# The opening of a fused attention and gated FP4 kernel: as a stage of its own behind a barrier, or as steps in the lists of the first batches

**Trace summary.** The page is one execution under the profiler, slowest core; times in us unless marked ns, Lnnn a source line. Parts: engine busy times, 40 slices in busy tenths (PEclk is TensorE's granted clock), DMA queues, the critical chain, the costliest instruction groups (busy, mean ns, idle before and its releaser), DMA issues.

```text
span 2037.4 us, 41650 instructions
## 1 busy us (share of the span) xinstructions
PE 1852.7 (91%) x12508; PEld 1316.0 (65%) x12508; DVE 1611.7 (79%) x5186; ACT 900.0 (44%) x1814; POOL 1106.1 (54%) x788
## 2 busy tenths in 40 slices
PE   4745789999999999999999999999999999999996
PEld 1222356767676776767676767767676767677765
DVE  5863987888888888978888888889788888888752
ACT  0111345445453635454454536354544545364532
POOL 1223464746564665747465646657474656466471
PEclk7757899999999999999999999999999999999998
DMA  7204122323232222223232322232232323222110
GB/s 215 85 11 111 36 79 71 114 71 102 60 102 70 86 68 86 87 70 112 70 102 60 103 70 85 68 87 87 70 112 70 102 60 101 72 84 68 52 64 21
DMA packets 129139, 165.32 MB, mean 81 GB/s; under 512 B 9821, under 2 KB 90718, under 8 KB 129028
## 3 DMA queue, kind: packets, MB, share of 16 engines
q1 hardware_dynamic: 129034, 164.29, 28.0%
HBM read 127.85 MB, written 36.41 MB: 81 GB/s over the span
## 4 chain that ended last, share of the span: by engine, by line
PE 57%; DVE 13%; issue 12%; POOL 5%; ACT 2%; DMA 1%; DVEq 0%; ACTq 0%; POOLq 0%; SPq 0%
PE ps L692 10%; PE ps L683 10%; PE ps L635 8%; PE ps L542 4%; PE ps L650 4%; PE ps L563 3%; PE ps L665 3%; PE ps L595 3%; POOL Pr L1062 3%; PE ps L550 2%; PE ps L611 2%; PE ps L591 2%; DVE st L859 2%; DVE nmax L927 2%; POOL slot L1094 1%
## 5 line engine op out<-in xcount | busy, mean ns | idle before, releaser
L1062 POOL TENSOR_TENSOR Pr<-Pr,Tz 128x768 f32<-128x768 f32 (+2 forms) x384 | 478.2, 1274 | 251.6 <-ACT Pr L749 249.8
L927 DVE CUSTOM_DVE_ANT_0 ps<-ps,future 128x512 f32<-128x512 f32 (+3 forms) x1024 | 474.8, 517 | 50.1 <-issue 49.7
L749 ACT ACTIVATE Pr<-ps 128x384 f32<-128x384 f32 x512 | 243.3, 489 | 373.7 <-PE ps L595 371.0
L683 PE MATMUL ps<-catT,w 128*128 128x256 f32 x1024 | 237.3, 380 | 0.7 <-ACT catT L810 0.7
L563 PE MATMUL ps<-KS,QS 108*128 108x512 bf16 (+3 forms) x1024 | 220.6, 306 | 17.2 <-DVE nmax L927 11.4
L692 PE MATMUL ps<-w,gT 128*128 128x256 f32 x1024 | 233.0, 381 | 0.9 <-ACT gT L821 0.9
L740 ACT ACTIVATE ps<-ps 128x512 f32<-128x512 f32 x256 | 150.4, 587 | 147.9 <-PE ps L591 145.9
L957 DVE SCALAR_TENSOR_TENSOR Pr<-ps,Tz 128x512 f32<-128x512 f32 x256 | 175.2, 685 | 46.7 <-ACT ps L740 40.3
L692 PEld LDWEIGHTS ps<-w,gT 128*128 128x128 f32 x1024 | 190.9, 190 | 25.8 <-ACT gT L821 1.3
L683 PEld LDWEIGHTS ps<-catT,w 128*128 128x128 f32 x1024 | 189.7, 190 | 26.7 <-ACT catT L810 1.0
L635 PE MATMUL ps<-wgT,xqT 128*128 128x352 f32 x512 | 178.7, 472 | 3.6 <-DVE slot L994 2.9
(11 more groups left out here) (214 smaller groups left out, 3262.1 us busy)
## 6 DMA issues: line engine op xcount, KB each, us to landing
Tz<-kernel_rows SPq DMA_DIRECT2D x128, 512.0 KB, 3.8
KS<-k_parts SPq DMA_DIRECT2D x32, 384.0 KB
QS<-q_parts SPq DMA_DIRECT2D x64, 192.0 KB
hY<-in_x SPq DMA_DIRECT2D x20, 512.0 KB, 4.9
xn<-in_x SPq DMA_DIRECT2D x20, 512.0 KB, 3.5
out<-y SPq DMA_DIRECT2D x16, 512.0 KB, 3.0
q_parts<-q_sp SPq DMA_DIRECT2D x16, 384.0 KB, 2.8
k_parts<-k_sp SPq DMA_DIRECT2D x16, 384.0 KB, 2.4
```

Source lines behind the costliest of these rows:

```text
L683: ins = mm(dst[:, i * n:(i + 1) * n], w1[:, c, f * P:(f + 1) * P], catT[:, c, hf * n:(hf + 1) * n], start=c == 0, stop=c == KD - 1)
L749: inc(af(Pr[:, p % 4, e, at:at + wd], src[:, 0:wd], ACT.Exp), "a_exp")
L927: ins = v.tensor_tensor_reduce(o, o, future[:, S - n:S], -1.0, 3e38, ALU.add, ALU.min, nmax[:, 2 * pl + e, it:it + 1])
L1062: ins = g.tensor_tensor(a, a, Tz[:, p % 2, :, P * j:P * j + PAST[j]], ALU.mult)
```

**Timings so far.**

| | us |
|---|---|
| time, median of 3 (lowest to highest) | 2038.28 (2036.96 to 2039.29) |
| the profiled execution, its own time | 2039.16 |
| its span in the profile | 2037.4 |
| busy over the span: TensorE matmul, weight load | 1852.7 (91%), 1316.0 (65%) |
| VectorE | 1611.7 (79%) |
| ScalarE, GpSimd | 900.0 (44%), 1106.1 (54%) |
| mean granted TensorE clock | 0.959 |

**Computes.**

```python
xn = _layernorm(x, axis=-1)
s = _L0_attn_ref(xn, ...)
g = _silu(_L0_ffn_ref(xn, w_gate, w_up, w_down))
x = x + s * g
...
# _L0_attn_ref: per batch, 16 heads
pooled = x.mean(axis=1)
gl = (pooled @ gate_w + gate_b).reshape(Bq, H, M)
mod = (pooled @ mod_w + mod_b).reshape(Bq, H, RMOD)
gl = gl + jnp.einsum('bhr,rhm->bhm', mod, mod_basis)
wts = _topk_sparse(gl.reshape(Bq * H, M), TOPK).reshape(Bq, H, M)
arg = jnp.einsum('hmwc,pc->hmwp', freqs, pos_kern) + phases[..., None]
kern_masks = jnp.einsum('hmw,hmwp->hmp', amps, jnp.sin(arg))
kern = jnp.einsum('bhm,hmp->bhp', wts, kern_masks)
causal_kern = ALPHA * _step(kern)[:, :, Sq - 1:] * window
scores = take(causal_kern, i - j) + qm + km + MIX * qc kc / sqrt(CR)   # causal
ctx = softmax(scores) @ v
h = _ln(x + ctx @ out_w + out_b); return _ln(h + gelu(h @ ffn_w1 + ffn_b1) @ ffn_w2 + ffn_b2)
...
# _L0_ffn_ref: blocks of 16, both operands rounded to FP4
h = silu(fp4_linear(x, w_gate)) * fp4_linear(x, w_up); return fp4_linear(h, w_down)
```

**Patch.** The five opening functions become steps (`pre:...`) in the head's lists, written out for each batch and each wave instead of as loops, between the steps of `pro` and `first`. The barrier goes, and waits on the opening's semaphores stand in the batches' steps that need its results. Weights have semaphores by group instead of one for all. Buffers are placed anew, so that batch 0's preparation can run beside the opening (the fourth input buffer leaves `xn`, the scaled sums leave `v_new`, the rounding of a weight matrix goes in halves through a smaller buffer), and only the rows and columns that no load fills are cleared. The arithmetic stays. The middle and end lists are not touched. The diff, cut:

```diff
-            pro:xload pro:splitio pro:load.0 pro:load.1 first:xload first:T.0 first:T.1 pro:mio.0 first:T.2 first:T.3
-            first:T.4 first:mio.1 first:splitio first:T.5 first:load.0 first:T.6 first:T.7 first:mio.0
+            pre:waves pro:xload pre:px.0 pre:px.1 pre:ld.w_proj pre:px.2 pre:px.3 pre:px.4 pre:ld.w_gate pre:ld.w_v
+            pre:px.5 pre:px.6 pre:ld.basis pre:px.7 pre:ld.c0 pre:px.8 pre:px.9 pre:px.10 pre:px.11 pre:ld.c1
+            pre:px.12 pre:ones pre:px.13 pro:splitio pro:load.0 pre:px.14 pre:px.15 pro:load.1 pre:ld.c2 pre:ld.w_rest
...
-            pro:norm pro:xq pro:proj.0 pro:proj.1 pro:proj.2 pro:xr pro:xr2 first:silu.0.0 first:silu.0.1 pro:v.0
...
+            pre:zero pre:fr.0 pre:fr.1 pre:fr.2 pre:fr.3 pre:st.0 pre:fr.4 pre:st.1 pre:cp.0 pre:fr.5 pro:norm
+            pre:st.2 pre:cp.1 pre:fr.6 pre:fr.7 pre:cp.2 pre:st.3 pre:fr.8 pre:cp.3 pre:st.4 pro:proj.0 pro:proj.1
+            pre:cp.4 pre:st.5 pre:st.6 pre:cp.5 pre:fr.9 pre:st.7 pre:fr.10 pre:cp.6 pre:cp.7 pre:ws.0 pro:proj.2
+            pro:v.0 pre:st.8 pre:st.9 pre:cp.8 pre:st.10 pre:cp.9 pre:wr.0 pre:fr.11 pre:fr.12 pre:st.11 pre:st.12
+            pre:fr.13 pre:ws.1 pre:fr.14 pre:st.13 pre:cp.10 pre:cp.11 pre:cp.12 pre:wr.1 pro:v.1 pro:mx.0.0.0
+            pro:mx.0.0.1 pro:mx.0.0.2 pro:mx.0.0.3 pro:mx.0.0.4 pro:mx.0.1.0 pre:cp.13 pre:st.14 pre:st.15
+            pro:mx.0.1.1 pro:mx.0.1.2 pre:cp.14 pro:mx.0.1.3 pre:cp.15 pro:mx.0.1.4 pre:mr pro:xq pre:pooled
+            pro:mx.0.2.0 pre:poolT pre:ws.2 pre:modT pro:mx.0.2.1 pro:mx.0.2.2 pre:peak pro:mx.0.2.3 pro:mx.0.2.4
+            pre:topk pro:mx.0.3.0 pre:fr.15 pro:mx.0.3.1 pre:kw pre:wr.2 pro:mx.0.3.2 pro:mx.0.3.3 pro:mx.0.3.4
+            first:norm pro:mfin.0 pre:soft first:proj.0 pre:join first:proj.1 pro:xr pro:xr2 first:proj.2
+            first:mx.1.0.0 first:mx.1.0.1 first:mx.1.0.2 first:mx.1.0.3 first:mx.1.0.4 pre:pad first:mx.1.1.0
+            first:mx.1.1.1 first:muld.0.0 first:xq first:muld.0.1 first:silu.0.0 first:mx.1.1.2 first:mx.1.1.3
+            first:silu.0.1 first:muld.1.0 first:hq.0 first:silu.1.0 first:silu.1.1 first:hq.1 first:muld.1.1
...
+            pre:arg.0 pre:arg.1 pre:arg.2 pre:arg.3 pre:arg.4 pre:arg.5 pre:arg.6 pre:sum.0 pre:sum.1 pre:arg.7
+            pre:arg.8 pre:arg.9 pro:xT.0 pro:xT.1 pre:arg.10 pre:arg.11 pre:sum.2 pre:sum.3 pro:proj.0 pro:proj.1
+            pre:sum.4 pro:v.0 pre:arg.12 pro:proj.2 pre:sum.5 pre:arg.13 pre:sum.6 pre:sum.7 pre:sum.8 pre:sum.9
+            pre:sum.10 pro:v.1 pre:arg.14 pre:sum.11 pre:sum.12 pro:mx.0.0.0 pro:mx.0.0.1 pro:mx.0.0.2 pro:mx.0.0.3
+            pro:mx.0.0.4 pro:mx.0.1.0 pro:mx.0.1.1 pro:mx.0.1.2 pro:mx.0.1.3 pre:sum.13 pro:mx.0.1.4 pre:sum.14
+            pre:sum.15 pre:sum.16 pre:sum.17 pro:mx.0.2.0 pre:poolT pre:mod pro:mx.0.2.1 pro:mx.0.2.2 pre:wt.0 pre:gl
+            pro:mx.0.2.3 pro:mx.0.2.4 pro:mx.0.3.0 pre:arg.15 pro:mx.0.3.1 pre:wide pre:kern pro:mx.0.3.2 pro:mx.0.3.3
+            pro:mx.0.3.4 pre:wt.1 pre:wt.2 pre:wt.3 pre:wt.4 pre:wt.5 pre:wt.6 pro:mT.0 first:xT.0 first:xT.1
+            first:proj.0 first:proj.1 first:proj.2 pre:wt.7 first:sc.0.0 first:sc.0.1 pre:wt.8 first:mx.1.0.0
+            first:mx.1.0.1 first:mx.1.0.2 first:mx.1.0.3 pro:xqT first:mx.1.0.4 first:mx.1.1.0 first:mx.1.1.1
+            first:gu.0.0 first:sc.0.2 first:sc.0.3 first:gu.0.1 first:sc.0.4 first:sc.0.5 first:mx.1.1.2
...
-PARTS = dict(head=dict(pro=-1, first=0), mid=dict(mid=0), end=dict(last=B - 1, tail=B))
+PARTS = dict(head=dict(pre=-2, pro=-1, first=0), mid=dict(mid=0), end=dict(last=B - 1, tail=B))
...
+                if which == "pre":
+                    prologue_sync(sp, s)
...
+                    if which == "first" and p < 2:
+                        sp.wait_ge(L["rows"], 16 * 5)
...
+                    if which == "first" and n == 0:
+                        pe.wait_ge(L["dens"], 1)
...
+                    if which == "pro":
+                        pe.wait_ge(L["dens"], 1)
+                        pe.wait_ge(L["wev"], len(weight_tiles) // 4)
...
-        x_in = [hY, y2, xnb, xn]
+        flat = lambda a: a.rearrange("p a e n -> p (a e n)")
+        sins = flat(Pr[:])[:, 0:H * S].rearrange("p (h n) -> p h n", h=H)
+        spare = flat(Pr[:])[:, H * S:H * S + NX * S].rearrange("p (i n) -> p i n", i=NX)
+        dens = flat(Pr[:])[:, H * S:H * S + NX * S].rearrange("p (q n) -> p q n", q=4)
+        soft = Tz[:].rearrange("p i e n -> p (i e) n")
+        tokens = lambda a: a.rearrange("p t d -> p (t d)")
+        x_in = [hY, y2, xnb, catT[:].rearrange("p k (c d) -> p (k c) d", d=D)]
         RB = T * B + 1
-        by_batch = v_new[:].rearrange("p t h d -> p (t h d)")[:, 0:B * RB]
-        mr_all = xnT[:].rearrange("p k s -> p (k s)")[:, 0:B * T]
-        minus_ones = xnT[:].rearrange("p k s -> p (k s)")[:, B * T:B * T + D]
-        pooled = xqT[0:B].rearrange("p k s -> p (k s)")[:, 0:D]
-        dens = Pr[:].rearrange("p a e n -> p (a e n)")[:, H * S:H * S + NX * S].rearrange("p (q n) -> p q n", q=4)
-        soft = Tz[:].rearrange("p i e n -> p (i e) n")
-        WN = KI * D
-        slots = slot[:].rearrange("p i n -> p (i n)")
-        wz = [slots[:, 0:WN], slots[:, WN:2 * WN], gT[:].rearrange("p f n -> p (f n)")[:, 0:WN]]
+        by_batch = v_cur[:].rearrange("p t h d -> p (t h d)")[:, 0:B * RB]
+        pooled = tokens(ctxn[0:B])[:, S + 2 * P:S + 4 * P]
+        win, zeros = tokens(ctxn[:])[:, 0:S], tokens(ctxn[:])[:, S:S + 2 * P]
+        WN, WH = KI * D, KI * D // 2
+        slots, g_flat = slot[:].rearrange("p i n -> p (i n)"), gT[:].rearrange("p f n -> p (f n)")
+        wz = [slots[:, 0:WN], slots[:, WN:2 * WN], g_flat[:, 0:WN]]
+        wm = slots[:, 2 * WN:2 * WN + WH]
...
+        sums, gl = ps[0:B, 4, 0:D], ps[0:B, 5, 0:H * M]
+        poolT_ps, modT_ps = ps[:, 5, D:D + KD * B], ps[:, 5, D + KD * B:D + KD * B + B]
+        wide_ps = ps[:, 5, D:D + H * B]
+        kern, arg = ps[:, 0:4, :], lambda h: ps[:, h % NX, :]
...
-            with sp.Fori(1, B // NX) as n:
-                for i in range(NX):
-                    sp.wait_ge(L["pool"], n * NX + (i - NX + 1))
-                    sp.dma_start(x_in[i][:], x_b[n * NX + i]).then_inc(x_sem[i], 16)
...
-            with dve.Fori(0, B // NX) as n:
-                for i in range(NX):
-                    dve.wait_ge(x_sem[i], n * 16 + 16)
...
-            dve.wait_ge(L["ready"], 5)
...
+        def prologue_sync(sp, s):
+            k = s[0]
+            if k == "waves":
+                sp.dma_start(freqs, w["waves"]).then_inc(L["waves"], 16)
+                sp.dma_start(pos, w["positions"]).then_inc(L["waves"], 16)
+            elif k == "px":
+                n = s[1]
+                if n >= NX:
+                    sp.wait_ge(L["pool"], n - NX + 1)
+                sp.dma_start(x_in[n % NX][:], x_b[n]).then_inc(x_sem[n % NX], 16)
+            elif k == "ld":
+                if s[1] == "basis":
+                    sp.wait_ge(L["zero"], N_MEMSETS)
+                for dst, src in loads[s[1]]:
+                    sp.dma_start(dst, src).then_inc(L[s[1]], 16)
...
+            elif k == "st":
+                n = s[1]
+                i = n % NX
+                dve.wait_ge(x_sem[i], 16 * (n // NX + 1))
+                if n >= NX:
+                    dve.wait_ge(L["mean"], n - NX + 1)
+                    dve.wait_ge(L["scaled"], n - NX + 1)
+                for t in range(T):
+                    ins = v.bn_stats(p_st[:, i, t, :], x_in[i][:, t, :])
+                ins.then_inc(L["stats"], 1)
+                dve.wait_ge(L["stats"], 2 * n + 1)
+                v.tensor_copy(p_ve[:, i, :], p_st[:, i, :, 0])
+                for t in range(T):
+                    ins = v.bn_aggr(p_mv[:, i, t, :], p_st[:, i, t, :])
+                ins.then_inc(L["stats"], 1)
+                dve.wait_ge(L["stats"], 2 * n + 2)
+                v.tensor_scalar(p_ve[:, i, :], p_mv[:, i, :, 1], EPS, None, ALU.add).then_inc(L["var"], 1)
+            elif k == "cp":
+                n = s[1]
+                i = n % NX
+                dve.wait_ge(L["rstd"], n + 1)
+                v.tensor_copy(mean_all[:, T * n:T * (n + 1)], p_mv[:, i, :, 0])
+                v.tensor_copy(rstd_all[:, T * n:T * (n + 1)], p_rstd[:, i, :]).then_inc(L["mean"], 1)
+                v.tensor_copy(by_batch[:, bass.ds(n * RB, T, step=B)], p_rstd[:, i, :]).then_inc(L["scaled"], 1)
+            elif k == "fr":
+                h = s[1]
+                dve.wait_ge(L["arg"], h + 1)
+                if h >= NX:
+                    dve.wait_ge(L["frac"], h - NX + 1)
+                v.tensor_scalar(spare[:, h % NX, :], arg(h), ROUND, -ROUND, ALU.add, ALU.add).then_inc(L["rnd"], 1)
+                dve.wait_ge(L["rnd"], h + 1)
+                v.tensor_tensor(sins[:, h, :], arg(h), spare[:, h % NX, :], ALU.subtract).then_inc(L["frac"], 1)
...
+            elif k == "ws":
+                i = s[1]
+                z, sc = wz[i], [w_sc[:, i, a, :] for a in range(3)]
```

(248 more changed lines are left out.)

474 lines of the change are left out of this document (138 added, 336 removed).

**Predicted.** Idle time of VectorE, the busiest engine, was taken to bound the kernel's start: 140 us of work plus 40 idle put the first score tile at 180 instead of 224.75 us, so 2038.3 - 45 = 1993 us, range 1972 to 2015.

**Outcome.** The kernel now needs 3.3% less time.

The kernel takes 1971.86 us (1970.32 to 1972.99), against 2038.78 us (2036.96 to 2039.46) for the kernel before beside it: a ratio of 0.9673, 95% interval 0.9656 to 0.9689, 67 us faster. The profiled execution took 1971.34 us, its span is 1969.5 us. TensorE's matmul busy time is 1841.2 us (93%), VectorE's 1598.7 us (81%).

A forecast was written before the change was run, and what follows sets the result against it.

The forecast's parts named there:

- No engine is full before the first score tile: Up to 224.75 us VectorE, the busiest engine, works 143.9 us and stands still for the other 81 us.
- Batch 0's chain: Batch 0's norm, projection, split, loads and maxima, claimed to run inside the waits of the opening's statistics; no separate size.
- the seam: Idle stretch around the old barrier: VectorE busy 9.15 of 23 us before it and 13.13 of 37 behind it.
- The removal of the barrier: Between opening and batch 0: dropping it and starting batch 0's load at once, claimed together, without a size of its own.
- VectorE's idle time until the first score tile: Before the first score tile: idle from 81 to 40 us, work near 140, tile at about 180 instead of 224.75 us.
- the waits that were counted as staying: Before the first score tile: start, some of hY's 17.2 us, TensorE's 7.2 us, tanh-to-transfer chain; 40 us idle in all.
- From the first score tile on nothing more would be won: To the end of batch 0's part VectorE is busy 74.00 of 85.25 us, TensorE 72.36, so no further gain.
- The rest, loop and end, would not move: Batches behind keep their code; nearly all 45 us won before the first score tile should reach the kernel's end.
- The fear on the other side: Before the first score tile: statistics steps awaiting late transfers block batch 0's maxima and weights' rounding; 2045 us; slower 0.04.

**Why the prediction had the direction and the mechanism right, and the gain too small.**

The forecast was 1993 us, with a range of 1972 to 2015; the measured 1971.86 us stand on the very edge of that range, 21 us below the forecast. The change turned the opening, a stage of its own behind a barrier, into steps in the lists of the first two batches. The kernel went from 2038.78 to 1971.86 us. The main cause is that the batches' steps now stand between the opening's steps in every engine's list. With the change's opening kept, all its steps put ahead of the batches' steps and nothing else altered, the kernel took 2025.62 us; with batch 0's preparation let in between them it took 1995.96 us; with its main part let in too, which is the change, 1971.86 us. So by the medians the first step of overlap is worth 29.7 us and the second 24.1 us. VectorE's idle time before batch 0's first score tile shows where they come from: 81.1 us with the opening's steps all ahead, 34.4 us in the change.

Point by point:

- *No engine is full before the first score tile, and VectorE is the busiest: 143.9 us of work in 224.75.* Right. After the change it is 135.98 us in 170.34.
- *Batch 0's chain would run inside the statistics' waits, and the seam would go.* Right, and shown by putting it back: with the opening alone behind the barrier, VectorE was busy for 36.05 us of the 61.40 between the barrier and the first score tile, and the kernel took 2022.36 us. But the prediction named batch 0's preparation alone. That part is worth 29.7 us. The other 24.1 us came with the steps of its main part, which include batch 1's load, normalisation and projection: with these behind the opening, VectorE was busy for 3.50 of 20 us while batch 1 was brought in. The forecast of 45 us didn't say that the gain needs both.
- *The removal of the barrier was named in one breath with the early start of batch 0.* Alone it is worth nothing that can be measured: with the barrier 2022.36 us, without it 2021.89 us, the lists being equal. An engine works its list in order, so a step of the next stage starts early only where it is written early.
- *VectorE's idle time until the first score tile would fall from 81 to about 40 us, and its work to near 140, which moves that tile to 180 us.* It fell to 34.4 us, and its work to 136.0, so that the tile came at 170.34 us. This is the term that was mis-sized: 54.4 us earlier instead of 45. Of the waits that were counted as staying, the one of 17.2 us for an input batch went altogether, and the one of 7.2 us for TensorE's small multiplications fell to 4.2; a new one of 9.3 us came.
- *From the first score tile on nothing more would be won.* By the marks this missed: the stretch from there to the loop's first load went from 110.15 to 102.14 us. The forecast took the steps on both sides of the tile for the same, and they aren't: the change's lists have batch 1's transposes and projections ahead of it. With the opening's steps all put ahead, the change's lists reached the tile at 221.31 us and took 103.77 us behind it; the batches' lists of before, behind the same opening, reached it at 214.80 us and took 110.07 us; both came to the loop's first load at 325 us. So some 6 of the 8.0 us are moved across the mark and no gain of their own. Between equal lists, from the opening's steps all ahead to the change, 51.0 us are won before the tile and 1.6 us behind it, so that the idea behind the step, that the overlap gains nothing in the dense stretch, nearly holds.
- *The rest, loop and end, would not move.* The span from the loop's first load to the end was 5.5 us shorter, but over the eight kernels that share this code it lay between 1696.0 and 1702.5 us without any order. As far as these executions tell, a gap of that size is not the change's doing.

The sum: 54.4 us before the first score tile, 8.0 us behind it in the head, 5.5 us in the loop and the end, 67.9 us of the span. The forecast had 45 us in the first term and nothing in the others.

The rewriting had other parts, which run alone when the opening stands apart: its own order of transfers, less clearing, waits by group. All together gave 14.7 us by the ratio of 0.9928 when the opening ran alone behind its barrier. Most of that is likely the order of the transfers, since the kernel before with only its large weights loaded behind the batches took 2025.34 us, 11.5 less than the kernel before beside it; no run gave the change's opening the old order of transfers without the overlap. These microseconds don't add to the overlap's: with the weights put back in front of all but the first four batches the interleaved kernel took 1969.06 us, a ratio of 0.9676 against 0.9673. VectorE then waited 8.2 us for a transfer, and without that 9.3 us for TensorE at batch 0's projection. Under the overlap the one wait took the place of the other.

The fear on the other side was that a step behind a late transfer would hold up everything in its list. In the change VectorE waits for no transfer before the first score tile; the same blocking came from TensorE instead. VectorE stood for 9.3 us at the first step that needs batch 0's projection, while TensorE had two sine waves and two batches' sums ahead of that projection. Those 9.3 us are more than a quarter of the 34.4 us of idle time that are left, and small beside the 46.5 us that went.

What stays open: how much of the 54.4 us comes from TensorE's higher clock. In the first 170.34 us the granted clock was 0.81 on average, against 0.69 and 0.67 in the two stretches of before. In the opening alone behind its barrier it was 0.79 and 0.66, and that kernel was only 14.7 us faster in all; with the opening's steps all ahead it was 0.75 up to the tile. That speaks against a large share, but no kernel changed the clock alone.

**What to carry to other kernels.**

Merge an opening with the first batches step by step in every engine's list; taking away the barrier alone did nothing here, where each engine works its list in order. Size the gain by the idle time of the busiest engine up to the point where its work becomes dense, and let in the second batch's preparation as well as the first's. When you compare stretches between two marks, see first whether steps have moved across a mark: a kernel with equal lists, and only the overlap taken back, tells such a shift from a gain. Once two stages overlap, a change that was worth 11.5 us in the sequential kernel (here, the order of loads) may be worth nothing, so measure it again after the overlap and not before.

**What the runs showed of the hardware.**

An untouched end can differ by 3 us between two executions through TensorE's clock alone. Windows of 15 us each, at the same place in the last batches, first the kernel before and then the one after:

```profile
1980.00:1995.00 15.00, 11.54 (x46) 9.15 (x47) 8.63 (x23) 2.88 (x6) 6.66 (x5) 0.83 0.10 35
```

```profile
1915.00:1930.00 15.00, 11.76 (x58) 9.47 (x58) 8.60 (x23) 4.35 (x8) 6.72 (x5) 1.00 0.22 72
```

The clock granted is 0.83 in one and 1.00 in the other. The timelines have the same transposes and the same output projection in both:

```profile
1977.60 1.51 PE L657 MATMUL ps<-ident,ctxn 128*128 128x128 f32 x8 [0.81 <-DVE ctxn L972]
1979.79 6.25 PE L665 MATMUL ps<-ow,catT 128*128 128x256 f32 x16 [0.69 <-ACT catT L805]
```

```profile
1912.66 1.09 PE L703 MATMUL ps<-ident,ctxn 128*128 128x128 f32 x8 [0.81 <-DVE ctxn L1039]
1914.49 3.72 PE L711 MATMUL ps<-ow,catT 128*128 128x256 f32 x16 [0.74 <-ACT catT L862]
```

The same sixteen matmuls took 6.25 us at a mean granted clock of 0.59, so mostly at the lower of the two levels (1.2 GHz), and 3.72 us at 1.00 (2.4 GHz). The transposes start 64.9 us apart in the two kernels, and the eight transposes behind the projection (of `hY`) start 67.8 us apart: the 3 us arise here. In the 20 us before the first of these transposes TensorE was busy for 16.58 us in both kernels and its granted clock was 1.00 in both, so its load doesn't tell the two apart.

The Trainium skill, "TensorE: Matmul & The Clock Gate", section "What's actually happening", says that a gate sets the array's clock by how busy TensorE has been of late, and names the half rate for an idle one. The means of the opening agree: 0.69 in the kernel before, where matmuls were under way for 86.27 of 163 us, and 1.00 in the first 60 us after the change, where they were for 51.69. The two ends above don't show it: equal busy time came before a fall in one and none in the other.
